# The odd blocks' PSUM copy of an attention loop moves from ScalarE to VectorE

### What does this kernel compute?

```python
xh = x.reshape(b, t, H, HD).transpose(0, 2, 1, 3)      # x is the layer-normed input
q_c_norm = _rms_norm(q of xh);  q = concat([q_c_norm, q_r])
k_c_norm = _rms_norm(k of xh);  k = concat([k_c_norm, k_r])
scores = jnp.einsum('bhqd,bhkd->bhqk', q, k) * scale
attn = jax.nn.softmax(scores + causal, axis=-1)
ctx = jnp.einsum('bhqk,bhkd->bhqd', attn, v_c)
out = jnp.einsum('bhtd,od->bhto', ctx, W_O)
...
x = x + attention(layernorm(x))
x = x + gelu(layernorm(x) @ w1 + b1) @ w2 + b2
```

### Which lines change?

In `emit_pair_ctx`, every copy from PSUM to `PT2` is made by VectorE; before, the odd blocks were copied by ScalarE. The copies' waits, tiles and widths are the same. The semaphore `ac_st`, which only the ScalarE copies raised, is no longer raised.

```diff
-                            if par == 0:
-                                P.step("dv", lambda v, par=par, qt_min=qt_min: v.tensor_copy(
-                                    PT2[par][:].rearrange("p (h f) -> p h f", f=512)
-                                    [:, :, qt_min * 128:512],
-                                    ptb[par][:].rearrange("p (h f) -> p h f", f=512)
-                                    [:, :, qt_min * 128:512]),
-                                    wait=[(pe_pt, trn)] + r_PT[par].waits(),
-                                    inc=dv_pt)
-                                ev_w = (dv_pt, dv_pt.n)
-                                rptb[par].set(dv_pt)
-                            else:
-                                P.step("ac", lambda a, par=par, qt_min=qt_min: a.activation(
-                                    out=PT2[par][:].rearrange(...)[:, :, qt_min * 128:512],
-                                    in_=ptb[par][:].rearrange(...)[:, :, qt_min * 128:512],
-                                    func=AF.Copy),
-                                    wait=[(pe_pt, trn)] + r_PT[par].waits(),
-                                    inc=ac_st)
-                                ev_w = (ac_st, ac_st.n)
-                                rptb[par].set(ac_st)
+                            P.step("dv", lambda v, par=par, qt_min=qt_min: v.tensor_copy(
+                                PT2[par][:].rearrange("p (h f) -> p h f", f=512)
+                                [:, :, qt_min * 128:512],
+                                ptb[par][:].rearrange("p (h f) -> p h f", f=512)
+                                [:, :, qt_min * 128:512]),
+                                wait=[(pe_pt, trn)] + r_PT[par].waits(),
+                                inc=dv_pt)
+                            ev_w = (dv_pt, dv_pt.n)
+                            rptb[par].set(dv_pt)
```

More of the change, by code:

```diff
@@ L816, in emit_pair_ctx @@
                             trn = pe_pt.n
-                            if par == 0:
-                                P.step("dv", lambda v, par=par, qt_min=qt_min: v.tensor_copy(
-                                    PT2[par][:].rearrange("p (h f) -> p h f",
-                                                          f=512)
-                                    [:, :, qt_min * 128:512],
-                                    ptb[par][:].rearrange("p (h f) -> p h f",
-                                                          f=512)
-                                    [:, :, qt_min * 128:512]),
-                                    wait=[(pe_pt, trn)] + r_PT[par].waits(),
-                                    inc=dv_pt)
-                                ev_w = (dv_pt, dv_pt.n)
-                                rptb[par].set(dv_pt)
-                            else:
-                                P.step("ac", lambda a, par=par, qt_min=qt_min: a.activation(
[L831 to L836, removed]
-                                    func=AF.Copy),
-                                    wait=[(pe_pt, trn)] + r_PT[par].waits(),
-                                    inc=ac_st)
-                                ev_w = (ac_st, ac_st.n)
-                                rptb[par].set(ac_st)
+                            P.step("dv", lambda v, par=par, qt_min=qt_min: v.tensor_copy(
+                                PT2[par][:].rearrange("p (h f) -> p h f",
+                                                      f=512)
+                                [:, :, qt_min * 128:512],
+                                ptb[par][:].rearrange("p (h f) -> p h f",
+                                                      f=512)
+                                [:, :, qt_min * 128:512]),
[3 more added lines that the diff above has]
+                            rptb[par].set(dv_pt)
                             for hi in range(2):
```

### What did one profiled run look like?

How to read it: one execution, slowest core, us unless ns; L and a number is a source line. 1 busy time by engine, 2 the same in 40 slices (tenths; PEclk the granted TensorE clock), 3 DMA queues, 4 the chain that set the end, 5 groups by cost and what they waited for, 6 DMA issues and landing times.

```text
span 11201.2 us, 103766 instructions; the slowest of 8 cores (11193.4 to 11201.2 us)
## 1 busy us (share of the span) xinstructions
PE 5921.6 (53%) x29865; PEld 2737.7 (24%) x29865; DVE 4480.3 (40%) x15953; ACT 3211.1 (29%) x5152; POOL 158.9 (1%) x312
## 2 busy tenths in 40 slices
PE   3344445534454454344545543445455477788778
PEld 1112222212222222112222221122222233333333
DVE  4544444454444444544444445444543111111111
ACT  2323333233232332333323332332332122221111
POOL 0000000000000000000000000000000000000000
PEclk5555555555555555555555555555555799999999
DMA  0000000000000000000000000000000411111101
GB/s 18 19 2 17 2 17 2 18 3 17 19 1 2 17 2 17 19 2 18 1 18 1 2 17 19 3 17 2 16 1 10 73 38 38 38 37 38 38 21 42
DMA packets 63864, 192.32 MB, mean 17 GB/s; under 512 B 8808, under 2 KB 8848, under 8 KB 62288
## 3 DMA queue, kind: packets, MB, share of 16 engines
q0 software_dynamic: 42624, 117.46, 4.5%
q1 hardware_dynamic: 20688, 68.24, 1.9%
HBM read 168.89 MB, written 67.11 MB: 21 GB/s over the span
## 4 chain that ended last, share of the span: by engine, by line
PE 40%; DVE 31%; issue 13%; ACT 13%; DVEq 1%; another core or an unknown queue 1%; ACTq 0%; SPq 0%; DMA 0%; POOL 0%; POOLq 0%
DVE S_sb L731 7%; PE ps_c L847 7%; PE pt_x L807 5%; ACT PT L830 5%; PE pt_y L807 5%; PE ps_a L1080 4%; PE ps_c L1056 4%; PE ps_b L1080 4%; DVE PT L818 4%; PE ps_d L1056 4%; DVE mcol L748 2%; DVE qn_tok L586 2%; DVE kst L612 2%; ACT P_B L778 2%; DVE S_sb L741 2%
## 5 line engine op out<-in xcount | busy, mean ns | idle before, releaser
L847 PE MATMUL ps_c<-PT,vst 128*64 128x512 bf16 (+3 forms) x2560 | 736.2, 557 | 1345.9 <-ACT PT L830 737.1
L818 DVE COPY PT<-pt_x 128x1024 bf16<-128x1024 bf16 (+1 forms) x640 | 408.7, 639 | 2474.5 <-PE pt_x L807 2474.2
L830 ACT ACTIVATE PT<-pt_y 128x1024 bf16<-128x1024 bf16 (+2 forms) x640 | 546.2, 853 | 2588.7 <-PE pt_y L807 2588.7
L778 ACT ACTIVATE P_A<-S_sb,negm,rstdq_win 128x256 bf16<-128x256 f32 (+15 forms) x512 | 660.8, 1291 | 1083.1 <-DVE negm L761 1082.9
L718 PE MATMUL ps_s<-kst,qst 128*128 128x512 bf16 (+3 forms) x1280 | 655.0, 529 | 527.1 <-DVE S_sb L731 392.8
L778 ACT ACTIVATE P_B<-S_sb,negm,rstdq_win 128x256 bf16<-128x256 f32 (+15 forms) x512 | 661.4, 1292 | 516.5 <-DVE negm L761 516.5
L731 DVE TENSOR_SCALAR_CACHE_REDUCE S_sb<-ps_s 128x512 f32<-128x512 f32 (+2 forms) x1152 | 673.9, 614 | 309.8 <-PE ps_s L718 293.9
L807 PE MATMUL pt_x<-id_bf,P_A 128*128 128x128 bf16 x2304 | 359.0, 305 | 746.1 <-ACT P_B L778 746.1
L847 PEld LDWEIGHTS ps_c<-PT,vst 128*64 128x64 bf16 x2560 | 205.4, 128 | 1649.5 <-issue 1649.5
L600 PE MATMUL pt_y<-id_bf,qn_tok 128*64 128x128 bf16 x1024 | 132.1, 310 | 883.3 <-DVE qn_tok L586 883.3
L1056 PE MATMUL ps_c<-Xn2T,w1b 128*128 128x512 bf16 x2048 | 485.4, 380 | 8.7 <-ACT hT L1066 7.7
(11 more groups left out here) (190 smaller groups left out, 8436.2 us busy)
## 6 DMA issues: line engine op xcount, KB each, us to landing
x_buf<-x SPq DMA_DIRECT2D x64, 512.0 KB, 6.8
x2s<-x_buf POOLq DMA_DIRECT2D x64, 512.0 KB, 6.3
x_buf<-x2s SPq DMA_DIRECT2D x64, 512.0 KB, 8.1
y<-x_buf POOLq DMA_DIRECT2D x64, 512.0 KB, 4.3
xln<-x POOLq DMA_DIRECT2D x64, 256.0 KB, 4.1
xln<-x2s POOLq DMA_DIRECT2D x64, 256.0 KB, 3.7
w1b<-W POOLq DMA_DIRECT2D x8, 1024.0 KB, 40.7
w2b<-W POOLq DMA_DIRECT2D x32, 256.0 KB, 77.2
```

Of the source, the lines that this page charges most:

```text
L778: P.step("ac", lambda a, P_sb=P_sb, po0=po0, klen=klen, slot=slot, spar=spar, rc=rc: a.activation(out=P_sb[:, po0:po0 + klen], in_=S2[spar ...
L818: P.step("dv", lambda v, par=par, qt_min=qt_min: v.tensor_copy(PT2[par][:].rearrange("p (h f) -> p h f", f=512) [:, :, qt_min * 128:512], ...
L830: P.step("ac", lambda a, par=par, qt_min=qt_min: a.activation(out=PT2[par][:].rearrange("p (h f) -> p h f", f=512) [:, :, qt_min * 128:512 ...
L847: P.step("pe", lambda t, hi=hi, grp=grp, v0=v0, par=par, qt_min=qt_min, j=j, nj=nj: t.matmul(ps_c[hi * HD:(hi + 1) * HD, qt_min * 128:512] ...
```

### How fast was the old version?

| | us |
|---|---|
| median of 3 runs (lowest to highest) | 11575.66 (11202.46 to 11581.8) |
| profiled execution, its own time | 11202.72 |
| span of the profiled core | 11201.2 |
| TensorE matmul busy | 5921.6 (53%) |
| VectorE busy | 4480.3 (40%) |
| ScalarE busy | 3211.1 (29%) |

### Faster or slower?

The edit saved 1.7% of the run time.

The kernel after takes 11034.58 us (median of 8 runs, 11032.78 to 11080.62); its ratio to the kernel before is 0.9832, 95% interval 0.9787 to 0.9877, so between 1.2% and 2.1% faster. The lowest runs of both, 11201.44 and 11032.78 us, stand 169 us apart, which is 1.5%. In some executions the cores of one half of the chip, or of both, show a lower granted clock and take longer, so before's median over 8 runs, 11284.51 us, can't be set against after's, the ratio leaves only the longest of such runs out, and in the profiled execution of after only cores 6 and 7 were not held back.

A forecast was written before the change was run, and what follows sets the result against it. It took TensorE's strict order in the context loop, waiting out each copy, as the bound. Savings of 119 to 127, 32 and 12 us, 163 to 171 less 5, took 11202.7 to 11040 us, range 10985 to 11090.

The forecast's parts named there:

- a deduction of 5 us: Taken off the summed gain of 163 to 171 us, for VectorE's longer instruction stream.
- its smallest term: Context loop, 128 copies of 256 columns: 0.38 us on ScalarE against about 0.29 on VectorE, saving 0.09 us each, 12 us.
- its base of 11202.7 us: Time of the profiled execution of the kernel before, from which the forecast of 11040 us was reckoned.
- Each copy lies on the path whole: Context loop: no transposes run during a copy, so TensorE waits 1.32 us for a full ScalarE copy, 1.01 for VectorE's.
- three terms: Savings on 640 swapped copies: 384 full ones 119 to 127 us, 128 of 768 columns 32, 128 of 256 columns 12.
- The straight line through VectorE's two widths: From 692 ns at 1024 columns and 425 at 512, estimated VectorE copies: 768 columns about 0.56 us, 256 about 0.29.
- VectorE has no other work between two copies: Context loop: VectorE's next instruction in program order is always the next copy, so nothing is added to the path.
- the rival: VectorE starts each of 640 copies 0.4 us late, costing 256 us, ending about 11295 us; no separate chance given.
- Freeing ScalarE brings nothing more: ScalarE's next exponential was said to wait for statistics after the context loop, so no further gain.
- TensorE's clock stays at 0.5 of full speed in attention: Claimed for attention, so that TensorE's own terms stay unchanged.

### Why was the prediction right or wrong?

**The cause.** The kernel got 169 us faster, 1.5%, because 640 PSUM copies moved to the engine that makes each of them sooner, in a loop where TensorE does nothing until the copy is there. TensorE's waits for copies fell from 1345.7 to 1181.9 us, 163.8 us of the 170.4 us by which the span of core 7 fell. The prediction had this mechanism right. It failed in a deduction of 5 us, in the size of its smallest term, in one of its reasons, and in leaving open what its base of 11202.7 us means for the gain.

**"Each copy lies on the path whole."** Right. The loop's order is eight transposes, a wait for the copy, two matmuls, and TensorE's wait is the copy's duration and about 0.3 us more on either engine: 1.32 us for a ScalarE copy of 1.024 us, 1.01 us for a VectorE copy of 0.692 us. So the two engines differ in the copy itself, and hardly in how soon TensorE goes on. With the even copies on ScalarE too the kernel took 11389.14 us, 1.7% longer than before, and TensorE's waits grew by 187 us: the same price with the other sign. With TensorE's order changed, so that the next block's transposes run beside the copy, the kernel with the odd copies on ScalarE took 9547.66 us, 15% less than before; part of that is a higher granted clock, told below.

**The sum, and the 5 us that failed.** Predicted were three terms, 119 to 127 us for the full copies, 32 us for those of 768 columns and 12 us for those of 256, together 163 to 171 us; from these 5 us were taken off for VectorE's longer instruction stream, which gave 11040 us. Measured were 11034.58 us. TensorE's waits fell by 124.7, 30.7 and 7.8 us for the three widths, 163 us in all, so the smallest term was put half too high (0.09 us a copy predicted, 0.06 measured) and the other two were right. The straight line through VectorE's two widths gave 0.56 and 0.29 us for the widths that it had not yet copied, and they took 557 and 293 ns. The 5 us were taken off without a row to show them, and no such cost appears: the lowest runs stand 169 us apart and the spans of core 7 170.4 us, 6.6 us more than the waits and not less. Where these 6.6 us come from was not settled.

**The base.** The prediction starts from 11202.7 us, one execution, and 11040 us is 1.5% below it. The median of the three times shown with it was 11575.66 us, from which 11040 us would be a fall of 4.6%, three times what was measured. The choice of base was good, since the lowest of 8 runs was 11201.44 us, but the prediction gives no reason for it.

**"VectorE has no other work between two copies."** Right. It still idles 1.93 us ahead of a full copy, so the rival, 0.4 us of lateness on each copy and about 11295 us, did not come about. VectorE was the busier of the two engines over the whole run, 40% against ScalarE's 29%, but in this loop both stand idle for most of the time, and only the latency of one copy counts.

**"Freeing ScalarE brings nothing more."** Right within a few us, but for a wrong reason, so this was luck. The prediction says that ScalarE's next exponential waits for statistics that come after the loop. In the program those statistics come ahead of the loop, and in 112 of the 128 loops the exponential waits for the loop's last transposes, which free `P_A` (the other 16 loops end a window). Before, it started right behind the last ScalarE copy, 0.44 us after the end of those transposes (core 5):

```profile
8516.60 0.31 PE L807 MATMUL pt_y<-id_bf,P_B 128*128 128x128 bf16 x1
8517.07 0.38 ACT L830 ACTIVATE PT<-pt_y 128x256 bf16<-128x256 bf16 x1 [2.87 <-PE pt_y L807]
8517.35 1.76 ACT L778 ACTIVATE P_A<-S_sb,negm,rstdq_win 128x1664 bf16<-128x1664 f32 x1
```

With ScalarE free it starts 0.16 us after them (core 7 of after):

```profile
8349.42 0.31 PE L807 MATMUL pt_y<-id_bf,P_B 128*128 128x128 bf16 x1
8349.89 1.77 ACT L778 ACTIVATE P_A<-S_sb,negm,rstdq_win 128x1664 bf16<-128x1664 f32 x1 [38.53 <-PE pt_y L807]
```

So the change did start an exponential earlier, and that is worth next to nothing: with all copies on VectorE and ScalarE made to run a copy of the old length at every odd block into a tile that nobody reads, the kernel took 11050.66 us; 153 of the 169 us stayed, although the exponential then started later than before (0.48 us after the transposes), and about 9 of the lost 15 are at a wait which only that kernel has.

**"TensorE's clock stays at 0.5 of full speed in attention."** Right: on core 7 the granted clock was 0.50 before and after, over the first 8500 us.

**What the trace says of the choice of engine.** ScalarE needs (1024 - 811) / 256 = 0.83 ns per column on these bf16 copies from PSUM, VectorE (692 - 425) / 512 = 0.52. The Trainium skill, on its page "Perfetto Trace Analysis", section Optimizing Scalar/DVE Operations, says that where VectorE has one of its performance modes it is the faster of the two, and that moving work to ScalarE may make sense when VectorE is saturated. The trace agrees that VectorE is the faster here, 692 ns against 1024, and it is far from saturated in the loop; whether one of its modes was at work no run shows. The Trainium skill's page "Advanced Engine Details and Errata", section The Read-Write Bubble, says that ScalarE is closer to PSUM and VectorE closer to SBUF, and to use them accordingly. Taken alone that points the other way, and here the measured copies decide against it: ScalarE's copy took 1024 ns from PSUM and 1058 ns from SBUF, far less of a difference than that between the engines.

**What the swap is worth elsewhere.** Its worth is the time that TensorE waits, not a fixed sum. In the changed order, swapping the engine took 117 us off, with 115 us less idle time of TensorE ahead of the context matmuls. At most 30 us had been expected there: that expectation hid the copies behind TensorE work at 0.5 of full speed, and the work had become faster.

### What carries over to other kernels?

In a loop where engines take turns, cost a step by its duration on each engine plus the wake-up that the trace shows, and give it to the engine with the shorter one, even if that engine has the higher busy share over the run. Before and after such a swap, look at TensorE's wait for the step: the sum of those waits moved by 164 us where the time moved by 170. The larger gain is in the order: with the next block's transposes issued ahead of the current block's matmuls, TensorE idled 222.5 us ahead of the context matmuls in place of 1345.7.

### What did the runs show of the hardware that was not expected?

Putting TensorE's transposes and matmuls back to back in the context loop raised its granted clock in a loop of 16 blocks from 0.50 to 0.92 of full speed, from its lower level (1.2 GHz) to the upper one (2.4 GHz) for most of the stretch read; in the kernel before, the same loop ran at 0.50 throughout, and in the new order the loops of four blocks still did. Where the clock rose, four transposes went from 0.61 to 0.40 us and two context matmuls from 0.64 to 0.41 us. So taking away short waits for copies gave back more than the waits: of the 1665 us that this kernel's span saves (11200.3 to 9535.3 us), the idle time ahead of the context matmuls makes 1123 us (1345.7 to 222.5), and TensorE's busy time on the loops' transposes and matmuls most of the rest, 496 us (2157.9 to 1661.9). The price is that a faster TensorE hides less: the ScalarE copy of 1.02 us, which fits beside the slower transposes and matmuls (at the start of the loop, before the clock rose, the matmuls behind such a copy did not wait), showed 0.33 us of wait again.
